# A spectral and LoRA tower: folds and scaled LoRA rows transposed by DMA instead of TensorE

## The chip, the cores and the metric

One core of one Trainium2 chip. The metric is the device time of one execution in microseconds (us). Engines: TensorE (PE, with PEld for its weight loads), VectorE (DVE), ScalarE (ACT), GpSimd (POOL), SyncE (SP).

## What is computed

A 64 x 128 x 1024 tensor h is made from state-space parameters (the kernel function). For each of the 64 channels c (128 rows of 1024 values):

```python
h = tok(log_dt, Lambda, x)                       # 64 x 128 x 1024
a = layernorm(h)
corr = irfft(|rfft(a)|^2)
weights, delay = top_k(corr, 6)
h = h + sum_k softmax(weights)[k] * roll(a, -delay[k])
y = layernorm(h)
coeffs = softmax((mean_rows(y) @ Wq.T) @ keys.T / sqrt(128))
h = h + y @ W_org.T + sum_e coeffs[e] * (y @ down[e]) @ up[e]
```

with 8 experts e of rank 64, so 512 LoRA columns.

## The kernel before

The stage `generate` makes the rows of h and stores them to k_rows. The stage `tower` then handles one channel (128 rows) per step. Each engine runs its own list of operations per step, written out by hand in the function `step(r, u)`; the helper `upto` makes the engine wait on a semaphore for a given channel, `has` says whether the channel exists, and `steps` runs step numbers -3 to 64, of which 2 to 59 are in a loop of two. In step i the engines work on channels i - 1 to i + 4 at once: an engine never passes an operation of its list whose wait is open.

All large products are in float16 pairs: a float32 operand is split into a high part (a ScalarE copy that rounds) and a low part (a VectorE subtraction), and each product is three passes (`PASSES`). In the text, a base chunk is 128 columns of the input against W: 3 passes x 2 halves = 6 matmuls of 512 columns; there are 8, and 4 LoRA chunks of 6 more.

What happens to a channel, with its names and lines:

- kt is loaded (SP, L736), its mean and variance are taken (`stats` on kt, VectorE, L957), rstd on POOL (L796, L798), xn is the normalized row (ScalarE, L859). SP stores kt twice to k_twice (L752), so that a rolled row is one run.
- xn is folded by symmetry into fo, four parts of 256: odd on POOL (L802, L814, L815), even on VectorE (L1027 to L1034). TensorE transposes fo in 8 blocks into PSUM tr (L1117), ScalarE and VectorE take the high and low part foT (L838, L978), and `forward` multiplies by the transform (L1103) into fe.
- sq is fe squared (ScalarE, L868), pw its sum of two halves (POOL, L808); it is transposed (4 blocks), split into pT (L876, L930), and `backward` (L1111) gives the correlation: osb (L890), cb (L1039, L1040). VectorE finds the three largest lags of one half, mirrors them and gets lags and values (L1042 to L1067), ScalarE their exponentials (L829), VectorE the weights wf (L962 to L968).
- POOL adds the row bases (L787) and issues five gathers of 512 KB out of k_twice into gb (L790). ScalarE starts x2 with the weighted row of kb (L851), VectorE adds the five gathers (L1009).
- x2 is normalized into x2n (stats2 on VectorE, L818 and L820 on POOL, L886 on ScalarE), transposed in 8 blocks into tr, split into xT (L896, L1049). xsum, xkq and sc (L942, L946, L949) are its row sum against the keys, and a matmul with mean_of (L1141) gives mean.
- `down_product` makes hps (L1079), VectorE scales it by the softmax into hs (L991), TensorE transposes hs in 4 blocks, and it is split into hT (L872, L926). `base` (L1086) and `lora_up` (L1094) sum up in acc, and VectorE writes acc + x2 back to x2 (L938), which SP stores (L739).

TensorE's order in step i: down_product(i), transposes of fo(i+2), mean(i), base chunks 0 to 2, forward(i+2), base 3 and 4, transposes of hs(i), transposes of pw(i+2), base 5 to 7, backward(i+2), LoRA chunks 0 and 1, transposes of x2n(i+1), LoRA chunks 2 and 3. VectorE's: write-back of i - 1, xsum to sc(i), stats of kt(i+3), weights(i+1), softmax(i), low part of foT(i+2), hs(i), four gather sums(i+1), low parts of hT(i) and pT(i+2), the fifth sum, stats2(i+1), even fold(i+3), cb and the search(i+2), low part of xT(i+1), lags and values(i+2). The transposes share tr, so each set waits until the one before it was read.

## Time and profile before

| | us |
|---|---|
| median of 3 runs | 2171.18 (2170.71 to 2171.68) |
| the profiled execution | 2169.25 |
| its span | 2167.4 |
| TensorE busy | 1928.2 (89%) |
| VectorE busy | 1853.5 (86%) |
| ScalarE busy | 796.6 (37%) |
| POOL busy | 828.6 (38%) |

The tower runs from about 275 us on; before it is `generate`. In a timeline a row is: start in us, length in us, engine, line, operation, output <- input, shapes, how many in a row; in brackets the idle time of the engine before it and what ended it. Lengths of neighbours can overlap, as operations are pipelined; the pitch is from start to start. In a costliest group there are the total busy us and the mean ns of one, then the idle time before them. In the windows: length, then busy us (and number of instructions) of PE, PEld, DVE, ACT and POOL, TensorE's granted clock as a share of full speed, the DMA rings' busy share, and GB/s. A DMA issue group ends with the us from issue to landing.

### The profile page before, as it was taken

How to read it: one execution, taken by the hardware profiler on the slowest of the kernel's cores; microseconds unless marked ns; L12 is line 12 of the kernel's file. 1: busy time of each engine (PE TensorE's matmuls, PEld its weight loads, DVE VectorE, ACT ScalarE, POOL GpSimd, SP SyncE). 2: the span in 40 equal slices, each digit the busy share in tenths (PEclk: the TensorE clock that was granted, in tenths of full speed). 3: DMA queues.
4: the chain of work that ended last, by engine and by line, in shares of the span. 5: the costliest groups of instructions: out<-in, count | busy, mean ns of one | idle time of the engine just before them, and what ended most of it. 6: DMA issues, size and time to landing. Idle time of an engine off the chain costs nothing.

```text
span 2167.4 us, 32865 instructions
## 1 busy us (share of the span) xinstructions
PE 1928.2 (89%) x10644; PEld 1115.5 (51%) x10644; DVE 1853.5 (86%) x3587; ACT 796.6 (37%) x1435; POOL 828.6 (38%) x913
## 2 busy tenths in 40 slices
PE   0467537999999999999999999999999999999998
PEld 0455423555555555555555555555555555555553
DVE  8999758888888888888888888888888888888874
ACT  6699832332333323333233332233323333233321
POOL 3000042444444444444444444444444444444431
PEclk9999858999999999999999999999999999999999
DMA  5277764555555545555555545555555555555542
GB/s 217 86 217 230 208 237 165 185 190 188 174 194 192 173 177 177 181 194 191 187 174 194 188 168 181 180 183 194 184 185 183 194 186 170 180 180 185 184 156 78
DMA packets 120071, 394.80 MB, mean 182 GB/s; under 512 B 12272, under 2 KB 12656, under 8 KB 119920
## 3 DMA queue, kind: packets, MB, share of 16 engines
q1 hardware_dynamic: 73968, 226.73, 29.3%
q0 software_dynamic: 46080, 167.79, 24.2%
q8 instruction: 11, 0.18, 0.0%
q14 instruction: 12, 0.10, 0.0%
HBM read 260.25 MB, written 134.22 MB: 182 GB/s over the span
## 4 chain that ended last, share of the span: by engine, by line
PE 31%; DVE 28%; DVEq 11%; issue 6%; POOL 5%; ACT 4%; DMA 2%; POOLq 0%; ACTq 0%
DVE x L1009 11%; PE acc L1086 11%; PE hps L1079 7%; PE acc L1094 4%; PE fe L1103 4%; PE tr L1117 3%; POOL pw L808 3%; DVEq L1011 2%; DVE st L914 2%; DVE x L938 2%; DVEq L916 2%; DMA gb<-k_twice,idx 2%; DVEq L1052 2%; DVE foT L978 2%; PE fe L1111 2%
## 5 line engine op out<-in xcount | busy, mean ns | idle before, releaser
L1086 PE MATMUL acc<-w,xT 128*128 128x512 f16 x3072 | 693.8, 379 | 0.0
L1009 DVE SCALAR_TENSOR_TENSOR x<-gb,wfac,x 128x1024 f32<-128x1024 f32 x320 | 521.3, 1629 | 27.8 <-DMA gb<-k_twice,idx 14.0
L1086 PEld LDWEIGHTS acc<-w,xT 128*128 128x128 f16 x3072 | 301.0, 99 | 320.0
L790 POOL DMA_INDIRECT gb<-k_twice,idx x320 | 307.8, 962 | 154.2 <-issue 154.2
L1094 PE MATMUL acc<-u,hT 128*128 128x512 f16 x1536 | 352.2, 379 | 1.9 <-DVE u L1022 1.0
L1079 PE MATMUL hps<-d,xT 128*128 128x512 f16 x1536 | 344.7, 381 | 9.9 <-DVE xT L1049 9.9
L1079 PEld LDWEIGHTS hps<-d,xT 128*128 128x128 f16 x1536 | 145.7, 98 | 204.0 <-DVE xT L1049 33.5
L1094 PEld LDWEIGHTS acc<-u,hT 128*128 128x128 f16 x1536 | 149.9, 98 | 156.6 <-DVE hT L926 1.4
L886 ACT ACTIVATE x2n<-x,n 128x1024 f32<-128x1024 f32 x64 | 79.4, 1240 | 382.2 <-POOL n L820 382.2
L582 PE MATMUL ps_k<-wav,wp 128*128 128x256 f32 x512 | 130.6, 419 | 77.9 <-DVE wp L566 77.9
L1103 PE MATMUL fe<-fwd,foT 128*128 128x256 f16 x1536 | 181.5, 276 | 10.4 <-DVE foT L978 9.7
L787 POOL TENSOR_TENSOR idx<-lag,rowbase 128x5 uint32<-128x5 uint32 x64 | 12.3, 193 | 448.3 <-DVEq L1067 448.3
L1103 PEld LDWEIGHTS fe<-fwd,foT 128*128 128x128 f16 x1536 | 149.3, 99 | 50.6 <-issue 14.6
L838 ACT ACTIVATE foT<-tr 128x1024 f16<-128x1024 f32 x64 | 65.5, 1023 | 271.2 <-PE tr L1117 271.2
L582 PEld LDWEIGHTS ps_k<-wav,wp 128*128 128x128 f32 x512 | 107.2, 212 | 101.0 <-ACT kst L522 54.0
L808 POOL TENSOR_TENSOR pw<-sq 128x512 f32<-128x512 f32 x64 | 113.3, 1771 | 78.9 <-ACT sq L868 78.9
L802 POOL TENSOR_TENSOR odd<-xn 128x511 f32<-128x511 f32 x64 | 98.9, 1545 | 99.4 <-ACT xn L859 99.4
L818 POOL TENSOR_TENSOR n<-c,mhalf 128x1 f32<-128x1 f32 x64 | 35.2, 550 | 250.3 <-DVEq L921 250.3
L531 ACT ACTIVATE pr<-wb,s2b 128x64 f32<-128x64 f32 x512 | 123.8, 335 | 14.8 <-DVE s2b L548 14.8
L814 POOL TENSOR_TENSOR fo<-odd 128x256 f32<-128x256 f32 x64 | 107.3, 1677 | 0.1
L938 DVE SCALAR_TENSOR_TENSOR x<-acc,scale,x 128x1024 f32<-128x1024 f32 x64 | 82.1, 1284 | 27.9 <-issue 16.2
L1111 PE MATMUL fe<-inv,pT 128*128 128x258 f16 x768 | 97.8, 277 | 8.5 <-DVE pT L930 8.5
(186 smaller groups left out, 2609.0 us busy)
## 6 DMA issues: line engine op xcount, KB each, us to landing
k_twice<-kt SPq DMA_DIRECT2D x128, 512.0 KB, 3.5
k_rows<-kst SPq DMA_DIRECT2D x64, 512.0 KB, 6.4
kt<-k_rows SPq DMA_DIRECT2D x64, 512.0 KB, 3.2
kb<-k_rows SPq DMA_DIRECT2D x64, 512.0 KB, 6.4
out<-x SPq DMA_DIRECT2D x64, 512.0 KB, 3.3
gb<-k_twice,idx POOLq DMA_INDIRECT x320, 7.2
wa<-in_w_re SPq DMA_DIRECT2D x16, 256.0 KB, 2.8
wb<-in_w_im SPq DMA_DIRECT2D x16, 256.0 KB, 3.0
```

Source lines behind the costliest of these rows:

```text
L531: last = nc.scalar.activation(pr[:, u, j, k], wb[:, u, j], ACT.Copy, scale=s2b[:, u, j, k:k + 1])
L582: last = nc.tensor.matmul(ps[:, j, q * PART:(q + 1) * PART], wp[:, u, j, 2 * q:2 * q + 2].rearrange("p a c -> p (a c)"), wav[:, u, j], sta ...
L790: G.indirect_dma_start(gb[:, s], None, twice[(u + 1) % 2], bass.IndirectOffsetOnAxis(ap=idx[:, s:s + 1], axis=0)).then_inc(gathered[s], 16)
L808: G.tensor_tensor(pw[:, :], sq[:, 0], sq[:, 1], ALU.add).then_inc(S["p_ready"], 1)
L814: G.tensor_tensor(fo[:, a, 2], lo, hi, ALU.subtract).then_inc(S["fold_odd"], 1)
L938: stt(x2[:, t], acc[:, :, :].rearrange("p a b -> p (a b)"), scale[:, 3:4], x2[:, t], ALU.mult, ALU.add).then_inc(S["out_ready"], 1)
L1009: last = stt(x2[:, t], gb[:, s], wf[:, t, s:s + 1], x2[:, t], ALU.mult, ALU.add)
L1079: m = mm(hps[:, :], x[:, a, c], d16[:, b, c], start=first, stop=last)
L1086: m = mm(acc[:, o], x[:, a, c], w16[:, b, c, o * 512:(o + 1) * 512], start=c == 0 and (a, b) == (0, 0), stop=False, skip_group_check=True)
L1094: m = mm(acc[:, o], hT[:, a, c], u16[:, b, c, o * 512:(o + 1) * 512], start=False, stop=c == RC - 1 and a == 1, skip_group_check=True)
L1103: m = mm(fe[:, part // 2, (part % 2) * Q:(part % 2 + 1) * Q], foT[:, a, 2 * part + c], fwd[:, b, 2 * part + c], start=c == 0 and (a, b) == ...
L1111: m = mm(fe[:, part, 0:MS], pT[:, a, 2 * part + c], inv[:, b, 2 * part + c], start=c == 0 and (a, b) == (0, 0), stop=c == 1 and a == 1)
```

## The change

- The transposes of fo and of hs leave TensorE. fo is split first into fh, and hs into hh (float16, high part by ScalarE, low part by VectorE, both from SBUF), and one transposing DMA each on SP's queue writes foT (16 blocks, 512 KB) and hT (8 blocks, 256 KB).
- ScalarE also gets the mean and variance of kt (`rows`, two sweeps with an accumulator, for channel i + 4 in step i), hs in eight pieces of 64 columns with a scale per row, and xT in eight pieces of 128 columns whose accumulators are xsum. The first product of the sum is put in a buffer of its own, part_sum.
- VectorE gets pw from POOL, loses xsum's reduction, the stats of kt and hs, and works out lags and weights with predicated copies; the gathers share three weights.
- POOL issues the gathers of channel i + 2 at the end of step i, without the addition for idx.
- TensorE waits for sc and multiplies mean ahead of the down product; base chunks are cut 2, 2 and 4.
- up has a staging buffer of its own, and the low parts of w and u are made in step -2.

Indentation is cut by twelve in what follows, and blank lines are left out.

Buffers:

```diff
-fo = sb("fo", [P, 2, 4, Q])
+fo = sb("fo", [P, 4, Q])
+fh = sb("fh", [P, 2, 4 * Q], F16)
+part_sum = sb("part_sum", [P, L])
+hh = sb("hh", [P, 2, ER], F16)
```

SyncE in a step, and ahead of the steps:

```diff
-    if has(r, u, 2):
-        if has(r, u, 1):
-            sp.wait_ge(S["acc0_done"], gone_need)
-        sp.dma_start(kb[:, :], k_rows[bass.ds(row2, H), :]).then_inc(base_loaded[t2], 16)
+    if has(r, u, 0):
+        sp.wait_ge(S["h_lo"], h_need)
+        sp.sem_inc(source_ready, 1)
+        sp.dma_start(hT[:, :, :, :].rearrange("p a c h -> p (a c) h"),
+                     hh[:, :, :].rearrange("p a f -> p (a f)"), transpose=True).then_inc(S["h_turned"], 16)
+    if has(r, u, 3):
+        sp.wait_ge(S["fold_lo"], fold_need)
+        sp.sem_inc(source_ready, 1)
+        sp.dma_start(foT[:, :, :, :].rearrange("p a c h -> p (a c) h"),
+                     fh[:, :, :].rearrange("p a f -> p (a f)"), transpose=True).then_inc(S["fold_turned"], 16)
     if has(r, u, 3):
         for copy in range(2):
...
             else:
                 sp.wait_ge(k_loaded[t3], 16 * ((2 * r + u + 3) // 2 + 1))
             sp.dma_start(copies[t3][copy], kt[:, t3]).then_inc(doubled[t3], 16)
+    if has(r, u, 3):
+        if has(r, u, 2):
+            sp.wait_ge(S["acc0_done"], init_need)
+        sp.dma_start(kb[:, :], k_rows[bass.ds(row3, H), :]).then_inc(base_loaded[t3], 16)
```

```diff
+sp.dma_start(half[:, :, :], w_chunks[:, WH:IC]).then_inc(half_loaded, 16)
 step(-2, 1)
-sp.dma_start(half[:, :, :], w_chunks[:, WH:IC]).then_inc(half_loaded, 16)
-step(-1, 0)
-step(-1, 1)
-sp.wait_ge(w_lo, 1)
-sp.dma_start(half[:, :, :], up.rearrange("(c p) o -> p c o", p=P)).then_inc(half_loaded, 16)
-steps(sp, step, FIRST + 3)
+sp.dma_start(up_st[:, :, :], up.rearrange("(c p) o -> p c o", p=P)).then_inc(up_loaded, 16)
+steps(sp, step, FIRST + 1)
```

POOL (the removed lines are its old order of the same operations, the sum pw and the addition idx):

```diff
+def scale1(r, u, off):
+    a = (u + off) % 2
+    upto(pool, "stats1", r, u, off)
+    upto(pool, "kept1", r, u, off - 2)
+    G.tensor_tensor(n1[:, a, 0:1], c1[:, a, 0:1], mhalf[:, :], ALU.pow).then_inc(S["rstd1"], 1)
+    upto(pool, "rstd1", r, u, off)
+    G.tensor_tensor(n1[:, a, 1:2], c1[:, a, 1:2], n1[:, a, 0:1], ALU.mult).then_inc(S["norm1"], 1)
 def step(r, u):
+    if at(r, u, FIRST):
+        scale1(r, u, 3)
     if has(r, u, 3):
         upto(pool, "xn_ready", r, u, 3)
         G.tensor_tensor(odd[:, 1:HALF], xn[:, 1:HALF], xn[:, L - 1:HALF:-1], ALU.subtract)\
             .then_inc(S["fold_odd1"], 1)
         upto(pool, "fold_odd1", r, u, 3)
+        upto(pool, "fold_lo", r, u, 2)
         lo, hi = odd[:, 1:Q + 1], odd[:, HALF - 1:Q - 1:-1]
+        G.tensor_tensor(fo[:, 2], lo, hi, ALU.subtract).then_inc(S["fold_odd"], 1)
+        G.tensor_tensor(fo[:, 3], lo, hi, ALU.add).then_inc(S["fold_odd"], 1)
...
+    if has(r, u, 4):
+        scale1(r, u, 4)
+    if has(r, u, 2):
+        if at(r, u, -2):
+            pool.wait_ge(down_lo, 1)
+        dma_upto(pool, doubled, r, u, 2, 32)
+        upto(pool, "x2_ready", r, u, 1)
+        upto(pool, "vals_ready", r, u, 2)
+        pool.sem_inc(may_gather, 1)
+        for s in range(GATHERS):
+            G.indirect_dma_start(gb[:, s], None, twice[u % 2],
+                                 bass.IndirectOffsetOnAxis(ap=lag[:, s:s + 1], axis=0)).then_inc(gathered[s], 16)
```

ScalarE (removed: foT's and hT's high parts out of tr, the one-piece xT, and the old places of what stands here as added):

```diff
+def rows(r, u, off):
+    a = (u + off) % 2
+    dma_upto(act, k_loaded, r, u, off)
+    A(swept[:, :], kt[:, a], ACT.Copy, accum_out=rows1[:, 0:1]).then_inc(S["row_sum"], 1)
+    upto(act, "row_sum", r, u, off)
+    A(c1[:, a, 1:2], rows1[:, 0:1], ACT.Copy, scale=-1.0 / L).then_inc(S["mean1"], 1)
+    upto(act, "mean1", r, u, off)
+    A(swept[:, :], kt[:, a], ACT.Square, bias=c1[:, a, 1:2], accum_out=rows1[:, 1:2])\
+        .then_inc(S["row_squares"], 1)
+    upto(act, "row_squares", r, u, off)
+    A(c1[:, a, 0:1], rows1[:, 1:2], ACT.Identity, scale=1.0 / L, bias=eps[:, :]).then_inc(S["stats1"], 1)
+act.wait_ge(const_ready, 5)
 def step(r, u):
+    if at(r, u, FIRST):
+        rows(r, u, 3)
+    if has(r, u, 3):
+        a = (u + 3) % 2
+        upto(act, "norm1", r, u, 3)
+        upto(act, "fold_even", r, u, 2)
+        upto(act, "fold_odd1", r, u, 2)
+        A(xn[:, :], kt[:, a], ACT.Identity, scale=n1[:, a, 0:1], bias=n1[:, a, 1:2]).then_inc(S["xn_ready"], 1)
     if has(r, u, 0):
         upto(act, "smax_done", r, u, 0)
         A(ex8[:, :], mean[:, :], ACT.Exp, scale=SCORE, bias=soft[:, 1:2],
           accum_out=soft[:, 2:3]).then_inc(S["sexp_done"], 1)
     if has(r, u, 3):
+        upto(act, "fold_turned", r, u, 2, 16)
+        upto(act, "fold_odd", r, u, 3, 2)
+        upto(act, "even_folded", r, u, 3)
+        A(fh[:, 0], fo[:, :, :].rearrange("p a b -> p (a b)"), ACT.Copy).then_inc(S["fold_hi"], 1)
+    if has(r, u, 0):
+        upto(act, "h_lo", r, u, -1)
+        upto(act, "coef_ready", r, u, 0)
+        upto(act, "down_done", r, u, 0)
+        for e in range(E):
+            last = A(hs[:, e * R:(e + 1) * R], hps[:, e * R:(e + 1) * R], ACT.Copy, scale=coef[:, e:e + 1])
+        last.then_inc(S["hs_ready"], 1)
+        upto(act, "h_turned", r, u, -1, 16)
+        upto(act, "hs_ready", r, u, 0)
+        A(hh[:, 0], hs[:, :], ACT.Copy).then_inc(S["h_hi"], 1)
     if has(r, u, 2):
         upto(act, "p_ready", r, u, 1)
         upto(act, "f_done", r, u, 2)
         A(sq[:, :, :], fe[:, :, :], ACT.Square, scale=1.0 / 32).then_inc(S["sq_done"], 1)
     if has(r, u, 2):
         upto(act, "i_done", r, u, 1)
         upto(act, "t2_done", r, u, 2)
         A(pT[:, 0].rearrange("p c h -> p (c h)"), tr[:, 0], ACT.Copy).then_inc(S["pT_hi"], 1)
+    if has(r, u, 2):
+        upto(act, "corr_done", r, u, 1)
+        upto(act, "i_done", r, u, 2)
+        A(osb[:, :], fe[:, 1, 0:M], ACT.Copy).then_inc(S["o_copied"], 1)
+    if has(r, u, 4):
+        rows(r, u, 4)
...
     if has(r, u, 1):
         upto(act, "norm2", r, u, 1)
...
         t = (u + 1) % 2
         A(x2n[:, :], x2[:, t], ACT.Identity, scale=n2[:, 0:1], bias=n2[:, 1:2]).then_inc(S["x2n_ready"], 1)
     if has(r, u, 2):
+        upto(act, "vals_ready", r, u, 2)
+        A(e4[:, :], pick[:, 1], ACT.Exp, bias=nv0[:, :], accum_out=wsum[:, 0:1]).then_inc(S["wexp_done"], 1)
     if has(r, u, 1):
         t = (u + 1) % 2
         upto(act, "base_done", r, u, -1)
         upto(act, "t3_done", r, u, 1)
+        upto(act, "sc_ready", r, u, 0)
+        for b in range(2):
+            for c in range(4 * b, 4 * b + 4):
+                last = A(xT[:, t, 0, c], tr[:, b, (c % 4) * P:(c % 4 + 1) * P], ACT.Copy,
+                         accum_out=xsum[:, c:c + 1])
+            last.then_inc(S["xT_hi"], 1)
+    if has(r, u, 2):
+        t = u % 2
+        upto(act, "x2_ready", r, u, 1)
+        upto(act, "wf_ready", r, u, 2)
+        dma_upto(act, base_loaded, r, u, 2)
+        A(part_sum[:, :], kb[:, :], ACT.Identity, scale=wf[:, t, 3:4], bias=wf[:, t, 4:5])\
+            .then_inc(S["acc0_done"], 1)
```

VectorE (removed: `xsum`'s reduction, `stats` of kt, the low parts of foT and hT, hs, the gather sum in one loop, and the old calculation of the lags and weights):

```diff
+def gather_sum(r, u, s):
+    t = (u + 1) % 2
+    weight = wf[:, t, s % MIRRORED:s % MIRRORED + 1]
+    if isinstance(r, int):
+        dve.wait_ge(gathered[s], 16 * (2 * r + u + 2))
+    else:
+        dve.wait_ge(gathered[s], r * 32 + 16 * (u + 2))
+    if s < GATHERS - 1:
+        stt(part_sum[:, :], gb[:, s], weight, part_sum[:, :], ALU.mult, ALU.add)
+        dve.drain()
+    else:
+        dma_upto(dve, out_stored, r, u, -1)
+        stt(x2[:, t], gb[:, s], weight, part_sum[:, :], ALU.mult, ALU.add)\
+            .then_inc(S["x2_ready"], 1)
 def step(r, u):
     if has(r, u, -1):
...
             ALU.mult, ALU.add).then_inc(S["out_ready"], 1)
     if has(r, u, 0):
         upto(dve, "mean_done", r, u, 0)
         V.tensor_reduce(soft[:, 0:1], mean[:, :], axis=AX, op=ALU.max)
         dve.drain()
         ts(soft[:, 1:2], soft[:, 0:1], -SCORE).then_inc(S["smax_done"], 1)
     if has(r, u, 3):
         upto(dve, "xn_ready", r, u, 3)
         V.tensor_tensor(evn[:, 1:HALF], xn[:, 1:HALF], xn[:, L - 1:HALF:-1], ALU.add)
         V.tensor_copy(evn[:, 0:HALF + 1:HALF], xn[:, 0:HALF + 1:HALF])
         dve.drain().then_inc(S["fold_even"], 1)
         lo, hi = evn[:, 0:Q], evn[:, HALF:Q:-1]
+        V.tensor_tensor(fo[:, 0], lo, hi, ALU.add)
+        V.tensor_tensor(fo[:, 1], lo, hi, ALU.subtract).then_inc(S["even_folded"], 1)
+    if has(r, u, 0):
+        upto(dve, "sexp_done", r, u, 0)
+        V.reciprocal(soft[:, 3:4], soft[:, 2:3])
+        dve.drain()
+        ts(coef[:, :], ex8[:, :], soft[:, 3:4]).then_inc(S["coef_ready"], 1)
+    if has(r, u, 1):
+        upto(dve, "acc0_done", r, u, 1)
+        for s in range(0, 4):
+            gather_sum(r, u, s)
+    if has(r, u, 0):
+        upto(dve, "h_hi", r, u, 0)
+        V.tensor_tensor(hh[:, 1], hs[:, :], hh[:, 0], ALU.subtract).then_inc(S["h_lo"], 1)
+    if has(r, u, 2):
+        upto(dve, "t2_done", r, u, 1)
+        upto(dve, "sq_done", r, u, 2)
+        V.tensor_tensor(pw[:, :], sq[:, 0], sq[:, 1], ALU.add).then_inc(S["p_ready"], 1)
+        V.tensor_copy(nk[:, :], n1[:, u % 2]).then_inc(S["kept1"], 1)
+    if has(r, u, 3):
+        upto(dve, "fold_hi", r, u, 3)
+        V.tensor_tensor(fh[:, 1], fo[:, :, :].rearrange("p a b -> p (a b)"), fh[:, 0], ALU.subtract)\
+            .then_inc(S["fold_lo"], 1)
+    if has(r, u, 2):
+        upto(dve, "pT_hi", r, u, 2)
+        V.tensor_tensor(pT[:, 1].rearrange("p c h -> p (c h)"), tr[:, 0],
+                        pT[:, 0].rearrange("p c h -> p (c h)"), ALU.subtract).then_inc(S["pT_lo"], 1)
+    if has(r, u, 1):
+        gather_sum(r, u, 4)
+    if has(r, u, 1):
+        dve.drain()
+        stats(x2[:, (u + 1) % 2], st2, mv2, c2, "stats2")
     if has(r, u, 2):
         upto(dve, "o_copied", r, u, 2)
         V.tensor_tensor(cb[:, 0:M], fe[:, 0, 0:M], osb[:, :], ALU.add)
         V.tensor_tensor(cb[:, HALF:Q:-1], fe[:, 0, 0:Q], osb[:, 0:Q], ALU.subtract)
         dve.drain().then_inc(S["corr_done"], 1)
+        V.max(best[:, 1], cb[:, 1:HALF + 1])
+        dve.drain()
+        V.max_index(i8[:, :], best[:, 1], cb[:, 1:HALF + 1])
+        V.tensor_copy(pick[:, 1, 0:3], best[:, 1, 0:3])
+        V.tensor_copy(pick[:, 1, 3:4], cb[:, 0:1])
+        ts(nv0[:, :], cb[:, 0:1], -1.0)
+        dve.drain()
...
+        ts(lag[:, 3:5], pick[:, 0, 0:2], -1.0, rowbase[:, 1:2], ALU.mult, ALU.add)
+        dve.drain()
+        ts(lag[:, 0:3], pick[:, 0, 0:3], rowbase[:, 0:1], None, ALU.add)
+        dve.drain().then_inc(S["vals_ready"], 1)
+    if has(r, u, 2):
+        t = u % 2
+        upto(dve, "wexp_done", r, u, 2)
...
+        dve.drain().then_inc(S["wf_ready"], 1)
...
     if has(r, u, 1):
         t = (u + 1) % 2
+        for b in range(2):
+            upto(dve, "xT_hi", r, u, 1, 2, 1 - b)
+            V.tensor_tensor(xT[:, t, 1, 4 * b:4 * b + 4].rearrange("p c h -> p (c h)"), tr[:, b],
+                            xT[:, t, 0, 4 * b:4 * b + 4].rearrange("p c h -> p (c h)"), ALU.subtract)\
+                .then_inc(S["xT_lo"], 1)
+        V.tensor_tensor(xkq[:, :, :], kq[:, :, :].rearrange("p c e -> p e c"),
+                        xsum[:, :].unsqueeze(1).broadcast_to([P, E, IC]), ALU.mult)
+        dve.drain()
+        upto(dve, "mean_done", r, u, 0)
+        V.tensor_reduce(sc[:, :], xkq[:, :, :], axis=AX, op=ALU.add).then_inc(S["sc_ready"], 1)
```

TensorE (removed: both transposes, the old places of mean, forward and backward, and the old chunk ranges 0 to 3, 3 to 5 and 5 to 8):

```diff
     if has(r, u, 0):
         upto(pe, "hs_ready", r, u, -1)
+        upto(pe, "sc_ready", r, u, 0)
+        mm(mean[:, :], mean_of[:, :], sc[:, :], start=True, stop=True).then_inc(S["mean_done"], 1)
+        upto(pe, "xT_lo", r, u, 0, 2)
         down_product(x).then_inc(S["down_done"], 1)
     if has(r, u, 2):
+        upto(pe, "corr_done", r, u, 1)
+        upto(pe, "fold_turned", r, u, 2, 16)
+        forward().then_inc(S["f_done"], 1)
     if has(r, u, 0):
         upto(pe, "out_ready", r, u, -1)
+        base(x, range(0, TURN_AT))
     if has(r, u, 2):
+        upto(pe, "pT_lo", r, u, 1)
+        upto(pe, "p_ready", r, u, 2)
+        transposes(tr[:, 0], pw[:, :], 4).then_inc(S["t2_done"], 1)
+    if has(r, u, 0):
+        base(x, range(TURN_AT, BACK_AT))
+    if has(r, u, 2):
+        upto(pe, "sq_done", r, u, 2)
+        upto(pe, "pT_lo", r, u, 2)
+        backward().then_inc(S["i_done"], 1)
     if at(r, u, 0):
         pe.wait_ge(w_lo, 1)
     if has(r, u, 0):
+        base(x, range(BACK_AT, IC)).then_inc(S["base_done"], 1)
     if has(r, u, 0):
+        if at(r, u, 0):
+            pe.wait_ge(up_lo, 1)
+        upto(pe, "h_turned", r, u, 0, 16)
+        lora_up(range(0, ROW_AT))
     if has(r, u, 1):
         upto(pe, "x2n_ready", r, u, 1)
         if has(r, u, 2):
             upto(pe, "pT_lo", r, u, 2)
         if has(r, u, 0):
+            upto(pe, "xT_lo", r, u, 0, 2)
         transposes(tr_flat, x2n[:, :], 8).then_inc(S["t3_done"], 1)
     if has(r, u, 0):
+        lora_up(range(ROW_AT, RC)).then_inc(S["acc_done"], 1)
+TURN_AT, BACK_AT, ROW_AT = 2, 4, 2
```

## Rows read from the trace of the kernel before

**Rows 1.** Busy time by engine in a window of 600 us of the tower.
```profile
1000.00:1600.00 600.00, 584.98 (x3326) 328.01 (x3324) 524.95 (x1116) 184.63 (x273) 265.35 (x294) 1.00 0.53 184
```

**Rows 2.** Line view of L938, and its last but one in the timeline.
```profile
L938 DVE SCALAR_TENSOR_TENSOR x<-acc,scale,x x62: 1282/1284/1285, 404.8 to 2141.7; 128x1024 f32<-128x1024 f32 x62
...
2117.04 1.28 DVE L938 SCALAR_TENSOR_TENSOR x<-acc,scale,x 128x1024 f32<-128x1024 f32 x1
```

**Rows 3.** The chain that ended last, shares by engine.
```profile
PE 31%; DVE 28%; DVEq 11%; issue 6%; POOL 5%; ACT 4%; DMA 2%; POOLq 0%; ACTq 0%
```

**Rows 4.** Timeline of one step: TensorE, and xT on ScalarE and VectorE.
```profile
1200.36 1.02 ACT L896 ACTIVATE xT<-tr 128x1024 f16<-128x1024 f32 x1 [1.42 <-PE tr L1117]
...
1201.42 1.22 DVE L1049 TENSOR_TENSOR xT<-tr,xT 128x1024 f16<-128x1024 f32 x1
...
1202.70 5.35 PE L1079 MATMUL hps<-d,xT 128*128 128x512 f16 x24
...
1207.89 1.04 PE L1117 MATMUL tr<-ident,fo 128*128 128x128 f32 x8
...
1208.76 0.29 PE L1141 MATMUL mean<-sc,mean_of 128*128 128x8 f32 x2
...
1208.91 4.04 PE L1086 MATMUL acc<-w,xT 128*128 128x512 f16 x18
...
1212.98 2.79 PE L1103 MATMUL fe<-fwd,foT 128*128 128x256 f16 x24
...
1215.61 2.75 PE L1086 MATMUL acc<-w,xT 128*128 128x512 f16 x12
...
1218.20 0.60 PE L1117 MATMUL tr<-ident,hs 128*128 128x128 f32 x4
...
1219.07 4.05 PE L1086 MATMUL acc<-w,xT 128*128 128x512 f16 x18
...
1222.96 1.49 PE L1111 MATMUL fe<-inv,pT 128*128 128x258 f16 x12
...
1224.28 2.75 PE L1094 MATMUL acc<-u,hT 128*128 128x512 f16 x12
```

**Rows 5.** ScalarE: four rows of the timeline, one costliest group.
```profile
36.04 0.20 ACT L267 ACTIVATE kq<-ps_kq 128x64 f32<-128x64 f32 x1
...
1211.71 0.27 ACT L843 ACTIVATE ex<-mean,soft 128x8 f32<-128x8 f32 x1 [1.72 <-DVE soft L905]
...
1211.87 0.19 ACT L843 ACTIVATION_READ_ACCUMULATOR ex<-mean,soft 128x1 f32 x1
1211.96 1.23 ACT L851 ACTIVATE x<-kb,wfac 128x1024 f32<-128x1024 f32 x1
...
L531 ACT ACTIVATE pr<-wb,s2b 128x64 f32<-128x64 f32 x512 | 123.8, 335 | 14.8 <-DVE s2b L548 14.8
```

**Rows 6.** Timeline of the same step, VectorE from xkq to sc.
```profile
1207.29 0.27 DVE L946 TENSOR_TENSOR xkq<-kq,xsum 128x64 f32<-128x64 f32 x1
1207.63 0.22 DVE L949 TENSOR_REDUCE sc<-xkq 128x8 f32<-128x64 f32 x1
```

**Rows 7.** Timeline, same step: VectorE's gather sums and POOL's folds.
```profile
1213.73 7.35 DVE L1009 SCALAR_TENSOR_TENSOR x<-gb,wfac,x 128x1024 f32<-128x1024 f32 x4
...
1214.40 1.73 POOL L802 TENSOR_TENSOR odd<-xn 128x511 f32<-128x511 f32 x1 [1.75 <-ACT xn L859]
...
1218.30 1.71 POOL L814 TENSOR_TENSOR fo<-odd 128x256 f32<-128x256 f32 x1
...
1222.37 1.27 DVE L1009 SCALAR_TENSOR_TENSOR x<-gb,wfac,x 128x1024 f32<-128x1024 f32 x1
```

**Rows 8.** A gather's issue in the timeline, and two DMA issue groups.
```profile
1208.32 0.95 POOL L790 DMA_INDIRECT gb<-k_twice,idx  x1 [0.31 <-issue]
...
k_twice<-kt SPq DMA_DIRECT2D x128, 512.0 KB, 3.5
...
gb<-k_twice,idx POOLq DMA_INDIRECT x320, 7.2
```

293 lines of the change are left out of this document (71 added, 222 removed).

## The prediction

> **What bounds it now.** I read the windows first: over 600 us of the tower TensorE is busy 584.98 us, VectorE 524.95, ScalarE 184.63, and the granted clock is 1.00 [rows 1]. So TensorE looks like the bound, with VectorE close. Second, the length of a step: the write-back of acc stands 62 times from 404.8 to 2141.7 us, and the one before the last starts at 2117.04 [rows 2]; 60 steps take 1712.2 us, **28.54 us a step**. Third, the chain that ended last: 31% TensorE, 28% VectorE, 11% VectorE's queue [rows 3]. It changes engines all the time, so a step is a ring of handovers with TensorE's work in it. What such a ring gives back must be read on one step's timeline.
>
> **TensorE's work in a step**, from start to start where it doesn't wait [rows 4]: down product 5.19, transposes of fo 0.87, mean 0.15, twelve base or LoRA products 2.59 (so 3.89 for eighteen), forward 2.63, transposes of hs and pw together 0.87, backward 1.32. With 48 base and 24 LoRA products (15.54) and the 8 transposes of x2n at 0.87 this is 5.19 + 0.87 + 0.15 + 15.54 + 2.63 + 0.87 + 1.32 + 0.87 = 27.44 us; the other 1.10 us of a step are waits.
>
> **What the change removes from it.** The 8 transposes of fo (0.87) and the 4 of hs (0.44) go to the DMA rings: 27.44 - 1.31 = **26.13 us**. Break-even is therefore a wait of 2.41 us a step. All else is about which handovers are then late.
>
> **Wait 1, in front of the down product.** Before, from ScalarE's start on the transposed x2n to the down product are 1202.70 - 1200.36 = 2.34 us: one copy of 1.02, one subtraction of 1.22 and the handovers [rows 4]; two LoRA chunks (2.59) just cover them. After, ScalarE makes xT in eight pieces of 128 columns, each with a read of the accumulator, to get xsum, and TensorE waits for sc and multiplies mean before the down product. One piece: 64 columns from PSUM take 0.20, and 1024 take 1.02, so 0.85 ns a column and 0.26 for 128 [rows 4, 5]. The accumulator's read starts before the piece has ended: the Exp of 8 columns with its read is followed by the next activation after 1211.96 - 1211.71 = 0.25 us [rows 5]. Lower bound 0.25 a piece; upper 0.25 + 120 x 0.85 ns = 0.35. I take 0.27, nearer to the lower, as the Exp also reads a bias and the pieces don't. Then 8 x 0.27 = 2.16, end of the last read 0.1, the second half's subtraction 0.61 (half of 1.22), xkq to sc 0.34 and sc 0.22 [rows 6], mean 0.15 and three handovers of some 0.08 (an estimate from 1201.38 to 1201.42 and 1202.64 to 1202.70, with the read of sc): 3.82 us. Less the cover of 2.59 is **1.23 us of waiting** (1.1 with 0.25 a piece, 1.9 with 0.35). VectorE's 1024-column reduction for xsum goes, but it was not on this path.
>
> **Wait 2, for the transposes of pw.** Count from the start D of the down product. f_done is at 5.19 + 2.63 = 7.8; TensorE gets to the transposes of pw after two base chunks, at 10.4. ScalarE stands in between with more to do than before, in this order: after xT come part_sum and xn (1.23 each, 0.1 overlapped [rows 5]), so xn ends about D + 0.8. POOL needs 1.73 for odd and 1.71 for each half of fo, beside VectorE's two-input work [rows 7]: D + 6.0. Then fh's high part 1.23: 7.3. hs in eight pieces of 64 with a pointer scale at 123.8 / 512 = 0.24 us [rows 5]: 9.2. hh's high part 0.7 (estimate, half of 1.23 and a start): 9.9. sq 1.02: 10.9. pw, moved from POOL to VectorE, 0.7 (half of a 1.27 us operation and a start): 11.6. That is a wait of 1.2 us as the upper bound. Lower bound 0: if POOL is quick, hs starts at down_done, D + 5.3, and p_ready is at 9.7. I take 0.8, nearer the upper, because POOL's rows in the steady step are the slow ones.
>
> **What costs nothing, and its cover.** VectorE loses the reduction, the statistics of kt, hs and the subtraction out of PSUM and gets pw and two subtractions from SBUF; its own four gather sums took 7.35 us beside POOL where one alone takes 1.27 [rows 7], and POOL gives up pw. VectorE is busy 524.95 / 600 x 28.54 = 25.0 us of a step before, and it loses more than it gets, so its own work stays under 26 us. ScalarE's new sweeps over kt (two of 1.23 and small ones, 3.5 us) come after osb: x2n is then out at about D + 21 where TensorE asks at D + 23.5. If that cover went, every further us would show. The indices are ready at the end of the step instead of at the start of the next; POOL issues a gather every 0.95 + 0.31 = 1.26 us [rows 8], so the five are issued by D + 27 and land before their sums. The wait that stands in SP's queue is new: for h_lo, then fold_lo, with both copies of k_twice and kb behind them. h_lo is at about D + 10.5, fold_lo at 12.6, and the copies waited for x2_ready anyway (about D + 14.8); kb is now late in the queue, but is needed at the end of the next step. The transfers are 256 KB and 512 KB; 512 KB rows here need 3.5 us (plain) or 7.2 us (gather) to landing [rows 8]. hT is asked for at D + 21, foT at D + 33, so they have 10 and 20 us: cost 0. The rings go from 0.53 busy [rows 1] by 0.75 MB on the 5.25 MB of a step (184 GB/s x 28.54 us) to about 0.61.
>
> The Trainium skill speaks on both sides of this. "VectorE: DVE Perf Modes", section The three transpose paths, has 1309 ns for one 128 x 128 block by the crossbar DMA and 390 ns on TensorE; as an estimate 24 blocks in a row would be 31 us a step, more than the step, and the change would lose. "Advanced Engine Details and Errata", section X-Bar Transpose (TRN2), says that such transfers run about as fast as plain ones, by which the sum stays as it is. No row of this trace decides between them.
>
> **Head and tail.** The low halves of w and u leave the first two steps (each as much as four 1024-column subtractions of 1.22 us [rows 4], 4.9 us), but the first fold now waits behind two loads of 2 MB in SP's rings and ScalarE's sweeps. I take 0, with 8 us either way.
>
> **Sum.** 26.13 + 1.23 + 0.8 = 28.16 us a step, 0.38 less than now; over the 61 steps that rows 2 span that is -23 us, on 2169.25 us of the profiled execution (span 2167.4) 2146. The median of the three runs is 2171.18, 1.9 above it: **2148 us**. Bounds: 26.13 + 1.1 + 0 = 27.2 gives -80, 2091; 26.13 + 1.9 + 1.2 = 29.2 gives +42, 2213, and 8 more with the head.
>
> **Rivals.**
> *Ring of handovers, slower.* ScalarE's row of jobs ahead of sq and its eight-piece xT are both at their upper bounds (3.1 us together, against the break-even of 2.41): 2213 us, up to 2225 with the head. For it: ScalarE now stands three times in the ring, and each job is in a fixed order behind POOL's folds. Against it: ScalarE is busy only 184.63 of 600 us [rows 1], so it catches up after each burst. It decides from 2.41 us of waits a step on.
> *Transfers in blocks, slower.* If each 128 x 128 block is a piece of work of its own on SP's queue at the 1.26 us that POOL needs for a gather [rows 8], 24 blocks are 30.2 us a step, more than 28.54: +1.7 x 61 = +101, 2273 us. It binds from 1.19 us a block for both together, and for hT alone from 10 us to landing. For it: no such transfer is in this trace. Against it: 512 KB of any kind lands in 7.2 us.
> *Waits just eat it, no change.* 2.3 to 2.5 us of waits: within 4 us of 2171.
> *Both waits hidden.* If sq is never late and pieces are short, 2091 us.
>
> **Chances.** A measurement of this kernel can tell 0.2% (4.3 us). Forecast 0.46, both hidden 0.07: faster 0.53. No change 0.09. Ring at its upper bounds 0.25, transfers in blocks 0.13: slower 0.38. The range takes in the bounds of both waits and of the head, 2092 to 2225; outside are the block transfers and some of the fully hidden case, 2 in 10. The forecast's own range is 2110 to 2165.
>
> **What would show it.** TensorE: no transposes of fo and hs; the pieces of xT at 0.25 to 0.35 us with 8 reads; from the last transpose of x2n to the down product 3.8 us, a gap of some 1.2 us in front of mean; a gap of 0 to 1.2 in front of the transposes of pw, released by VectorE's pw, itself behind sq. VectorE no longer full. SP: h_turned landed before the base chunks end. I am wrong if TensorE waits for h_turned or fold_turned, if x2n is late (ScalarE's sweeps then hold it), if the gathers land late on fuller rings, or if the step is not near 28.2 us.

## The result, and the profile after

The changed kernel takes **2185.98 us** (median of 4 runs, 2184.56 to 2186.77) where the kernel before takes 2171.43 beside it (2170.71 to 2172.81): 1.0065 times the time, 95% interval 1.0048 to 1.0083. It is slower by 14.6 us; 2148 was forecast.

The window of 600 us in the tower (busy us of PE, PE's weight loads, DVE, ACT and POOL, then clock, DMA share, GB/s), and the line view of the write-back of acc, L990 now:

```profile
1000.00:1600.00 600.00, 557.15 (x3058) 300.20 (x3057) 465.39 (x1050) 301.80 (x878) 194.64 (x252) 1.00 0.66 210
```

```profile
L990 DVE SCALAR_TENSOR_TENSOR x<-acc,scale,x x64: 1273/1276/1284, 391.5 to 2180.5; 128x1024 f32<-128x1024 f32 x64
```

Against [rows 1] TensorE is down from 584.98 to 557.15 us and VectorE from 524.95 to 465.39, with the clock at 1.00 as before. All three computing engines have room, and yet no step got shorter. In the kernel before, the line view without its stretch has the same 64 write-backs:

```profile
L938 DVE SCALAR_TENSOR_TENSOR x<-acc,scale,x x64: 1282/1284/1285, 375.9 to 2163.0; 128x1024 f32<-128x1024 f32 x64
```

These two rows split the difference of the two profiled executions (2186.77 and 2169.25 us, 17.5 apart where the medians are 14.6 apart). 63 steps take 1787.1 us before (28.37 each) and 1789.0 after (28.40): **+1.9 us** in the whole tower. The first write-back comes at 391.5 instead of 375.9: **+15.6 us** in the head. What lies behind the last one is 2167.4 - 2163.0 = 4.4 and 2185.0 - 2180.5 = 4.5: +0.1. Together 17.6, which is the difference of the spans. These means take in the shorter steps at both ends. In the steady part, the write-backs between 450 and 2060 us, a step is (2032.7 - 462.6) / 55 = 28.55 us before and (2051.6 - 448.9) / 56 = 28.62 after.

**One step.** TensorE in the timeline of after (start, us, what it did, and in brackets the idle time ahead of it with what ended it):

```profile
1201.22 2.75 PE L1120 MATMUL acc<-w,xT 128*128 128x512 f16 x12
1204.97 0.66 PE L1151 MATMUL tr<-ident,pw 128*128 128x128 f32 x4 [1.00 <-DVE pw L1023]
1205.46 2.75 PE L1120 MATMUL acc<-w,xT 128*128 128x512 f16 x12
...
1217.15 1.04 PE L1151 MATMUL tr<-ident,x2n 128*128 128x128 f32 x8
1218.02 2.75 PE L1128 MATMUL acc<-u,hT 128*128 128x512 f16 x12
1221.70 0.39 PE L1164 MATMUL mean<-sc,mean_of 128*128 128x8 f32 x2 [0.92 <-DVE sc L1101]
1221.94 5.34 PE L1113 MATMUL hps<-d,xT 128*128 128x512 f16 x24
```

The transposes of fo and hs of [rows 4] are gone. Counted from start to start, wait 1 is 1221.70 - 1218.02 - 2.59 = 1.09 us and wait 2 is 1204.97 - 1201.22 - 2.59 = 1.16; four transposes that start after a wait take 0.49 instead of 0.43, and mean 0.24 instead of 0.15. So a step is 26.13 of work, 0.15 for those two starts and 2.25 of waits: 28.53. The waits of the whole steady part, 450 to 2060 us (us in total, times, longest), say the same:

```profile
PE tr L1151 <- DVE pw L1023: 59.9, 56, 1.1
PE mean L1164 <- DVE sc L1101: 54.1, 56, 1.0
```

**Ahead of mean.** The first and the last of the eight pieces of xT, the first piece's read, and VectorE behind them:

```profile
1218.27 0.28 ACT L936 ACTIVATE xT<-tr 128x128 f16<-128x128 f32 x1 [3.42 <-issue]
1218.45 0.20 ACT L936 ACTIVATION_READ_ACCUMULATOR xT<-tr 128x1 f32 x1
...
1220.04 0.32 ACT L936 ACTIVATE xT<-tr 128x128 f16<-128x128 f32 x1
```

```profile
1220.48 0.69 DVE L1094 TENSOR_TENSOR xT<-tr,xT 128x512 f16<-128x512 f32 x1 [0.34 <-ACT xT L936]
1221.09 0.26 DVE L1097 TENSOR_TENSOR xkq<-kq,xsum 128x64 f32<-128x64 f32 x1
1221.42 0.22 DVE L1101 TENSOR_REDUCE sc<-xkq 128x8 f32<-128x64 f32 x1
```

A piece with its read comes every 0.25 us ((1220.04 - 1218.27) / 7), and from the first piece to the down product 1221.94 - 1218.27 = 3.67 us pass.

**Ahead of pw's transposes.** ScalarE and VectorE in the same step:

```profile
1201.48 1.03 ACT L896 ACTIVATE sq<-fe 128x1024 f32<-128x1024 f32 x1
```

```profile
1203.62 0.69 DVE L1018 TENSOR_TENSOR hh<-hs,hh 128x512 f16<-128x512 f32 x1
1204.23 0.68 DVE L1023 TENSOR_TENSOR pw<-sq 128x512 f32<-128x512 f32 x1
```

sq ended at 1202.51. pw started 1.72 us later, since it stood in VectorE's queue behind four gather sums and the low half of the scaled rows. ScalarE did not hold it. The step after this one shows the sums and the squares whole:

```profile
1226.85 5.36 DVE L978 SCALAR_TENSOR_TENSOR part_sum<-gb,wfac,part_sum 128x1024 f32<-128x1024 f32 x4
...
1230.00 1.02 ACT L896 ACTIVATE sq<-fe 128x1024 f32<-128x1024 f32 x1
```

sq ends there 1231.02 - 1221.94 = 9.1 us after the start of the down product. TensorE could take the transposes of pw 10.4 us after it.

**The transfers.** DMA queue and issues after (packets, MB, share of 16 engines; then the median us to landing), and the queue before:

```profile
q1 hardware_dynamic: 274672, 277.07, 40.7%
...
foT<-fh SPq DMA_TRANSPOSE x64, 4.3
hT<-hh SPq DMA_TRANSPOSE x64, 3.1
```

```profile
q1 hardware_dynamic: 73968, 226.73, 29.3%
```

hT has landed 3.1 us after its issue and foT 4.3 after, and in the steady part TensorE never waits for either.

**The head.** TensorE's first down product started at 340.89 before and at 363.18 after. ScalarE and VectorE ahead of it, after and then before:

```profile
318.22 3.69 ACT L915 ACTIVATE w<-half,scale 128x4096 f16<-128x4096 f32 x1
321.82 3.69 ACT L917 ACTIVATE u<-up_st,scale 128x4096 f16<-128x4096 f32 x1
325.53 1.28 ACT L927 ACT_TABLE_LOAD   x1
326.83 0.30 ACT L927 ACTIVATE e<-pick,nv 128x4 f32<-128x4 f32 x1
```

```profile
328.54 4.48 DVE L1086 SCALAR_TENSOR_TENSOR w<-half,scale,w 128x4096 f16<-128x4096 f32 x1
332.94 5.49 DVE L1089 SCALAR_TENSOR_TENSOR u<-up_st,scale,u 128x4096 f16<-128x4096 f32 x1
...
340.97 5.37 DVE L978 SCALAR_TENSOR_TENSOR part_sum<-gb,wfac,part_sum 128x1024 f32<-128x1024 f32 x4
```

```profile
310.20 0.30 ACT L829 ACTIVATE e<-val,nv 128x6 f32<-128x6 f32 x1 [2.77 <-DVEq L1067]
```

```profile
316.85 1.28 DVE L1009 SCALAR_TENSOR_TENSOR x<-gb,wfac,x 128x1024 f32<-128x1024 f32 x1 [2.16 <-DMA gb<-k_twice,idx]
```

The first tile's exponential e waits behind the high halves of w and u on ScalarE, and its gather sums behind their low halves on VectorE: they start 16.6 us and 24.1 us later than before. These halves are not all of it. VectorE had the first tile's lags out at 319.46, which is already 9.3 us after the start of the exponential before. The second tile, the down weights d and the first tile's squares, after and then before:

```profile
292.13 1.06 ACT L848 ACTIVATE swept<-kt 128x1024 f16<-128x1024 f32 x1 [4.65 <-DMA kt<-k_rows]
...
298.75 4.48 DVE L1082 SCALAR_TENSOR_TENSOR d<-gb,scale,d 128x4096 f16<-128x4096 f32 x1 [10.01 <-ACT d L911]
...
307.88 1.01 ACT L896 ACTIVATE sq<-fe 128x1024 f32<-128x1024 f32 x1
```

```profile
295.07 1.02 ACT L868 ACTIVATE sq<-fe 128x1024 f32<-128x1024 f32 x1 [0.35 <-PE fe L1103]
```

The second tile is now loaded behind half of w and is first used at 292.13, where VectorE had it at 287.05 before. The two halves of d (3.69 and 4.48 us) come next on ScalarE and VectorE, and then the second tile's fold. In both engines' new lists that fold stands ahead of the first tile's squares and pw, so the squares start 12.8 us later. TensorE's first forward also waits once for a transposing transfer and starts at 294.34 instead of 290.60.

6.7 of the 22.3 us at the first down product come back by the first write-back. Step 0 no longer holds u's low half (four pieces, 4.87 us at 364.10 before); the rest of the 6.7 has no row of its own.

### The profile page after: what moved, and what is told of

Its sections match the earlier page's. It is cut to its first block, busy times and chain, and to the rows that moved or that the text cites. A ratio compares the mean times of both kernels' runs of the same rounds, so it can differ in the third digit from the quotient of the medians.

```text
span 2185.0 us, 33128 instructions
## 1 busy us (share of the span) xinstructions
PE 1850.9 (85%) x9876; PEld 1037.6 (47%) x9876; DVE 1679.4 (77%) x3392; ACT 1158.2 (53%) x3291; POOL 621.3 (28%) x787
## 3 DMA queue, kind: packets, MB, share of 16 engines
q1 hardware_dynamic: 274672, 277.07, 40.7%
## 4 chain that ended last, share of the span: by engine, by line
PE 31%; DVE 28%; issue 14%; ACT 7%; DVEq 6%; DMA 1%; ACTq 0%; SPq 0%
PE acc L1120 23%; DVE part_sum L978 14%; ACT xT L936 6%; PE fe L1145 4%; DVE evn L1000 4%; DVE fo L1005 2%; PE tr L1151 2%; DVE xT L1094 2%; DVEq L1002 2%; DVE pw L1023 2%; DVE x L990 2%; DVEq L996 2%; PE hps L1113 1%; DVEq L1010 1%; DMA kt<-k_rows 1%
## 5 line engine op out<-in xcount | busy, mean ns | idle before, releaser
L838 POOL DMA_INDIRECT gb<-k_twice,lag x320 | 307.0, 959 | 178.5 <-DVEq L1064 99.3
L978 DVE SCALAR_TENSOR_TENSOR part_sum<-gb,wfac,part_sum 128x1024 f32<-128x1024 f32 x256 | 328.5, 1283 | 14.3
L1094 DVE TENSOR_TENSOR xT<-tr,xT 128x512 f16<-128x512 f32 x128 | 88.5, 692 | 245.2 <-ACT xT L936 245.2
L936 ACT ACTIVATE xT<-tr 128x128 f16<-128x128 f32 x512 | 133.6, 293 | 221.6 <-issue 211.4
L879 ACT ACTIVATE fh<-fo 128x1024 f16<-128x1024 f32 x64 | 67.7, 1057 | 197.5 <-DVE fo L1006 197.5
L901 ACT ACTIVATE pT<-tr 128x512 f16<-128x512 f32 x64 | 38.2, 597 | 208.3 <-PE tr L1151 208.3
L905 ACT ACTIVATE osb<-fe 128x257 f32<-128x257 f32 x64 | 24.8, 387 | 213.1 <-PE fe L1145 213.1
L1151 PE MATMUL tr<-ident,pw 128*128 128x128 f32 x256 | 42.7, 290 | 102.8 <-DVE pw L1023 102.8
L886 ACT ACTIVATE hs<-hps,coef 128x64 f32<-128x64 f32 x512 | 111.0, 326 | 13.4 <-PE hps L1113 13.3
L936 ACT ACTIVATION_READ_ACCUMULATOR xT<-tr 128x1 f32 x512 | 114.7, 224 | 0.0
```

Source lines behind the costliest of these rows:

```text
L838: G.indirect_dma_start(gb[:, s], None, twice[u % 2], bass.IndirectOffsetOnAxis(ap=lag[:, s:s + 1], axis=0)).then_inc(gathered[s], 16)
L886: last = A(hs[:, e * R:(e + 1) * R], hps[:, e * R:(e + 1) * R], ACT.Copy, scale=coef[:, e:e + 1])
L936: last = A(xT[:, t, 0, c], tr[:, b, (c % 4) * P:(c % 4 + 1) * P], ACT.Copy, accum_out=xsum[:, c:c + 1])
L978: stt(part_sum[:, :], gb[:, s], weight, part_sum[:, :], ALU.mult, ALU.add)
L1094: V.tensor_tensor(xT[:, t, 1, 4 * b:4 * b + 4].rearrange("p c h -> p (c h)"), tr[:, b], xT[:, t, 0, 4 * b:4 * b + 4].rearrange("p c h -> p ...
```

## The experiments

Eleven kernels ran, each timed beside the kernel before, whose medians lie from 2168.87 to 2171.43. "us a step" is from the first write-back to the last, by 63.

| run | us | ratio to before, 95% | first write-back | us a step |
|---|---|---|---|---|
| the change | 2185.98 | 1.0065, 1.0048 to 1.0083 | 391.5 | 28.40 |
| row1 | 2105.17 | 0.9705, 0.9689 to 0.9721 | 389.7 | 27.12 |
| pw3 | 2113.57 | 0.9742, 0.9726 to 0.9758 | 389.5 | 27.27 |
| both | 2075.41 | 0.9565, 0.9549 to 0.9581 | 390.3 | 26.65 |
| halves | 2185.12 | 1.0071, 1.0054 to 1.0088 | 386.0 | 28.47 |
| head | 2173.30 | 1.0008, 0.9999 to 1.0018 | 378.0 | 28.39 |
| both_head | 2063.08 | 0.9502, 0.9486 to 0.9518 | 377.3 | 26.66 |
| both_twice | 2074.53 | 0.9554, 0.9538 to 0.9570 | 388.4 | 26.66 |
| both_hpe | 2080.64 | 0.9579, 0.9563 to 0.9595 | 390.2 | 26.73 |
| best | 2071.46 | 0.9549, 0.9533 to 0.9565 | 377.5 | 26.78 |
| pt_first | 2069.23 | 0.9536, 0.9520 to 0.9552 | 377.2 | 26.74 |
| mean_behind | 2423.51 | 1.1164, 1.1146 to 1.1183 | 395.8 | 32.12 |

**row1: x2n's transposes one LoRA chunk earlier**, so that three chunks cover the way to mean.

```
-            TURN_AT, BACK_AT, ROW_AT = 2, 4, 2
+            TURN_AT, BACK_AT, ROW_AT = 2, 4, 1
```

> The changed kernel with the transposes of x2n one LoRA chunk earlier (one of four chunks before them, three behind; was two and two). Theory A (the step is a ring with two open waits: 1.09 us ahead of mean, made by xT in eight pieces and the way to sc, and 1.16 us ahead of the transposes of pw): the extra chunk covers 1.30 us, so the first wait goes and the step is 0.9 to 1.1 us shorter, 61 steps, 2119 to 2131 us. Theory B (the rings' load, 0.67 busy instead of 0.53, sets the step by late transfers): the wait moves elsewhere, 2180 to 2190. Rival to A: x2n comes only 0.5 us before TensorE asks for it, so TensorE waits there instead and little is won.

2105.17 us, 14 us below the range that I had expected. The waits left in the steady part are one row:

```profile
PE tr L1151 <- DVE pw L1023: 58.2, 58, 1.7
```

Wait 1 is gone from TensorE's time and nothing took its place. It was a real price of the change, and the order of two groups was enough to be rid of it.

**pw3: the fourth gather sum behind pw.**

```
-                    for s in range(0, 4):
+                    for s in range(0, 3):
                         gather_sum(r, u, s)
...
                     V.tensor_copy(nk[:, :], n1[:, u % 2]).then_inc(S["kept1"], 1)
+                if has(r, u, 1):
+                    gather_sum(r, u, 3)
```

> The changed kernel with VectorE's fourth gather sum moved behind hh's low part, pw and nk (three sums ahead instead of four). Theory A: the wait ahead of pw's transposes is VectorE's own queue (sq is ready 1.7 us before pw starts), so 1.34 us less in the queue closes the wait of 1.16: 2113 to 2125 us. Theory C (what the prediction said: ScalarE's row of jobs ends last, sq releases pw): pw can't start before sq, and the wait stays above 0.8 us, 2165 to 2186. Theory B: 2180 to 2190.

2113.57 us, at the fast end of theory A. Had ScalarE's chain to sq held pw, moving a job of VectorE would have given nothing; instead the wait at pw is gone and only this is left:

```profile
PE mean L1166 <- DVE sc L1103: 55.8, 58, 1.0
```

**both: the two together.**

> Both moves together. Theory A: the two waits are independent, so the gains add up: 2.0 to 2.25 us a step, TensorE has no wait left but its 26.3 us of work, 2050 to 2065 us. If another handover then ends last (x2n, gathers, VectorE at 22 of 26.3 us), it is 2070 to 2110. Theory B: 2180 to 2190.

2075.41 us, in the weaker of the two expected ranges. TensorE is then nearly full:

```profile
1000.00:1600.00 600.00, 592.05 (x3262) 320.11 (x3261) 500.67 (x1126) 320.11 (x946) 209.60 (x272) 1.00 0.70 223
```

```profile
PE tr L1153 <- DVE pw L1023: 20.1, 58, 0.7
```

The savings against the change are 80.8, 72.4 and 110.6 us: 43 us less than the sum, of which the 20 us of this row are a part: with TensorE no longer held at mean, it gets to pw earlier and finds VectorE not done. The other half I have not traced; row1 alone gave 1.28 us a step, 0.19 more than the wait that it removed. One thing that works against both is VectorE's first fold of xn, which stands ahead of pw: it takes 0.93 us in row1, 1.47 in pw3 and 1.68 in both (medians; see pt_first).

**halves: the low parts of w and u, and u's high part, spread over steps -1 and 0.**

```
-                    act.wait_ge(up_loaded, 16)
-                    A(u16[:, 0], up_st[:, :, :], ACT.Copy, scale=scale[:, 2:3]).then_inc(up_hi, 1)
...
                     A(part_sum[:, :], kb[:, :], ACT.Identity, scale=wf[:, t, 3:4], bias=wf[:, t, 4:5])\
                         .then_inc(S["acc0_done"], 1)
+                if at(r, u, -1):
+                    act.wait_ge(up_loaded, 16)
+                    A(u16[:, 0], up_st[:, :, :], ACT.Copy, scale=scale[:, 2:3]).then_inc(up_hi, 1)
...
+                if at(r, u, -1):
+                    dve.wait_ge(w_hi, 1)
+                    stt(w16[:, 1, WH:IC], half[:, :, :], scale[:, 0:1], w16[:, 0, WH:IC],
+                        ALU.mult, ALU.subtract).then_inc(w_lo, 1)
                 if has(r, u, 1):
                     gather_sum(r, u, 4)
...
                     stats(x2[:, (u + 1) % 2], st2, mv2, c2, "stats2")
+                if at(r, u, 0):
+                    dve.wait_ge(up_hi, 1)
+                    stt(u16[:, 1], up_st[:, :, :], scale[:, 2:3], u16[:, 0], ALU.mult, ALU.subtract).then_inc(up_lo, 1)
```

The old places of w's and u's low halves, at the end of step -2, are gone with it.

> The changed kernel with the high half of u and the low halves of w and u where the kernel before had them (w's low half in step -1 ahead of the fifth gather sum, u's high half at the end of step -1, its low half in step 0), instead of all in step -2. Theory H (a part of the later first write-back, 391.5 instead of 375.9 us, is these halves: 7.4 us on ScalarE ahead of the exponentials and 10 us on VectorE ahead of the first gather sums): the first down product starts 10 to 15 us earlier, of which some 5 to 9 are given back in steps -1 and 0: first write-back at 383 to 388 us, 2177 to 2182 us in all. Rival: the head is late by SP's order of the loads and by the transposing transfers alone: no change, 2184 to 2188.

2185.12 us: the whole time is in the rival's range, and the miss is mine. The head was not as the rival had it, though. The first down product came at 353.65, 9.5 us earlier, and the first write-back 5.5 us earlier, both near theory H; by the fifth write-back 1.0 us of this was left (505.1 against 506.1), and at the 64th, at 2179.7, 0.8. u's high part now ran at 352.88 on ScalarE, ahead of xn and of the exponential of step 0. I take this for what the first steps paid for the time that step -2 had been spared; no run shows it alone. Shifting the work was not enough.

**head: the halving where the engines idle in the head.**

```
+                if at(r, u, -3):
+                    sp.dma_start(half[:, :, :], w_chunks[:, WH:IC]).then_inc(half_loaded, 16)
+                    sp.dma_start(up_st[:, :, :], up.rearrange("(c p) o -> p c o", p=P)).then_inc(up_loaded, 16)
...
                     A(xn[:, :], kt[:, a], ACT.Identity, scale=n1[:, a, 0:1], bias=n1[:, a, 1:2]).then_inc(S["xn_ready"], 1)
+                if at(r, u, -2):
+
+                    act.wait_ge(half_loaded, 32)
+                    A(w16[:, 0, WH:IC], half[:, :, :], ACT.Copy, scale=scale[:, 0:1]).then_inc(w_hi, 1)
...
+                if at(r, u, -2):
+                    act.wait_ge(up_loaded, 16)
+                    A(u16[:, 0], up_st[:, :, :], ACT.Copy, scale=scale[:, 2:3]).then_inc(up_hi, 1)
...
                                     pT[:, 0].rearrange("p c h -> p (c h)"), ALU.subtract).then_inc(S["pT_lo"], 1)
+                if at(r, u, -2):
+                    dve.wait_ge(w_hi, 1)
+                    stt(w16[:, 1, WH:IC], half[:, :, :], scale[:, 0:1], w16[:, 0, WH:IC],
+                        ALU.mult, ALU.subtract).then_inc(w_lo, 1)
```

The two loads stand in SP's step -3 behind the load of tile 1; u's high half stands behind the pw copy and ahead of osb; and ScalarE takes d's high half ahead of `rows` instead of behind it. The old places are gone.

> The changed kernel, but for the halving of the weights in the head: the loads of the w half and of u are issued right behind the load of the second tile (no longer ahead of it), ScalarE takes the high half of down ahead of the second tile's row statistics, of w behind the normalization of tile 1 and of u behind the pw copy of step -2, and VectorE the low half of w there too, behind pT's; nothing changes in the loop. Theory H (the head's 15.6 us to the first write-back come from what waits behind these halves: kt(1) behind the w half on the ring, the exponential behind 7.4 us on ScalarE, the gather sums behind 4.5 us of w's low half on VectorE): the gather sums of the first tile start 8 to 16 us earlier, the first down product comes some 13 to 18 us earlier, and the whole takes 2167 to 2174. Rival (as with the halves spread over steps -1 to 1, later steps give it back, since something else holds them): the first down product is earlier, but the whole takes 2182 to 2187.

2173.30 us, as theory H had it: 12.7 us less than the change and level with the kernel before. The exponential came at 314.74, the down product at 349.49 and the first write-back at 378.0, with 28.39 us a step as in the change. On ScalarE and VectorE:

```profile
297.01 3.69 ACT L873 ACTIVATE w<-half,scale 128x4096 f16<-128x4096 f32 x1
...
305.56 3.70 ACT L909 ACTIVATE u<-up_st,scale 128x4096 f16<-128x4096 f32 x1
...
314.74 0.30 ACT L929 ACTIVATE e<-pick,nv 128x4 f32<-128x4 f32 x1 [0.87 <-DVEq L1070]
```

```profile
322.58 1.28 DVE L980 SCALAR_TENSOR_TENSOR part_sum<-gb,wfac,part_sum 128x1024 f32<-128x1024 f32 x1
```

So the loss of the change against the kernel before is its head. This kernel moves the loads, d's high half and the halving of w and u, so their shares in the 13 us are not told apart; halves, which left the loads and d where they were, got 5.5 us at the first write-back.

**both_head: this head and both orders.**

> The head of the run before it, on the kernel with both orders (one LoRA chunk ahead of the x2n transposes, three gather sums ahead of pw; 2075.4 before). Theory H: the same 12 to 18 us off, 2057 to 2064. Rival: given back, 2072 to 2077.

2063.08 us, 5.0% faster than the kernel before: the head's 12 us and the steps' 110 add up. It is the fastest kernel of the study.

**both_twice: each transposing transfer sent twice.**

```
                                  hh[...], transpose=True).then_inc(S["h_turned"], 16)
+                    sp.dma_start(h_scratch, hh[...], transpose=True).then_inc(h_again, 16)
...
                                  fh[...], transpose=True).then_inc(S["fold_turned"], 16)
+                        sp.dma_start(fold_scratch, fh[...], transpose=True).then_inc(fold_again, 16)
```

> The kernel with both orders, and each transposing transfer of a step sent twice: the second copy of the LoRA rows and of the fold goes into the staging of u, which nobody reads any more (ScalarE waits for the second copies too before it overwrites the source; tile 0 to 2's folds are not doubled). Theory A (the transposing transfers lie beside other work, on the ring as for their waits): within 4 us of 2075.4, although the DMA share rises from 0.70 to about 0.81 and SP issues 3 us more a step. Theory B (transfers are what the loop's loads and gathers lose by, so that a step pays for them): the gathers land later, the fourth gather sum or pw waits for them, 0.3 us a step and up, 2095 or more.

2074.53 us against 2075.41, theory A. The DMA share rose to 0.86, more than the 0.81 that I had expected, and the landings of hT and foT are within 0.1 us of the single ones:

```profile
q1 hardware_dynamic: 469136, 325.85, 55.2%
...
foT<-fh SPq DMA_TRANSPOSE x64, 4.4
hT<-hh SPq DMA_TRANSPOSE x64, 3.2
```

Doubling the transposing transfers cost this kernel no time that can be told.

**both_hpe: the scaled rows turned by TensorE again**, with the halving behind the turn; the fold still goes by a transfer.

```
-                    sp.dma_start(hT[...], hh[...], transpose=True).then_inc(S["h_turned"], 16)
...
-                    A(hh[:, 0], hs[:, :], ACT.Copy).then_inc(S["h_hi"], 1)
+                    A(hT[:, 0]..., tr[:, 1], ACT.Copy).then_inc(S["h_hi"], 1)
...
+                    transposes(tr[:, 1], hs[:, :], RC).then_inc(S["h_turned"], 1)
                     transposes(tr[:, 0], pw[:, :], 4).then_inc(S["t2_done"], 1)
```

> The kernel with both orders, but the scaled LoRA rows are turned by TensorE again: four float transposes ahead of pw's (0.49 us), ScalarE halves the turned rows behind the pw copy and VectorE takes the low half behind pT's; the halving of the unturned rows (ScalarE 0.63, VectorE 0.42 ahead of pw) and the transfer with 8 blocks are gone. TensorE is busy 592 of 600 us in that kernel, so by the theory that its work now sets the step this costs 0.5 to 0.8 us a step: 2103 to 2127. Rival (the step is set by the handover to pw, which loses the 0.42 of the low half ahead of it and the 0.35 of wait): 2076 to 2095.

2080.64 us, by the rival: 5.2 us more than both. TensorE does 0.44 us more a step, but the wait of 0.35 at pw is gone (0.3 us are left of it in the whole steady part), and TensorE is busy 599.08 of 600 us. The low half no longer stands ahead of pw on VectorE, and four more transposes stand ahead of pw's on TensorE; the run does not tell these two apart. Halving first and turning the scaled rows by a transfer is thus worth little here, once the waits are out of the way: 5 us by the steps of the profiled executions (26.73 against 26.65), 3 us by the two ratios to the kernel before, whose intervals overlap. The fold, the larger part of the change in its title, was not tried on its own.

**best: pw ahead of the low half of the scaled rows.**

```
-                    V.tensor_tensor(hh[:, 1], hs[:, :], hh[:, 0], ALU.subtract)...
                     V.tensor_tensor(pw[:, :], sq[:, 0], sq[:, 1], ALU.add)...
                     V.tensor_copy(nk[:, :], n1[:, u % 2])...
+                    V.tensor_tensor(hh[:, 1], hs[:, :], hh[:, 0], ALU.subtract)...
```

> The kernel with both orders and the new head (2063.1), and VectorE adds pw ahead of the low half of the scaled LoRA rows (0.42 us) instead of behind it. Theory A (the wait of some 0.35 us that TensorE still has ahead of pw's transposes, 58 times, is that low half in front of pw; the LoRA rows have slack): that wait goes, and the time falls by up to 20 us, to 2043 to 2050. Rival (pw is held by ScalarE's squares, which end about where the third sum does, so that nothing is gained, or the wait shows up elsewhere): 2059 to 2065.

2071.46 us: 8.4 us more than both_head, not 13 to 20 less. The wait at pw went as expected, and another came one handover further on:

```profile
PE fe L1150 <- DVE pT L1035: 34.8, 57, 0.6
```

In both_head the backward product starts 1223.38 - 1209.16 = 14.22 us after the down product and pT's low half has ended 0.15 us ahead of it, at 1222.55 + 0.68; here it starts 1227.74 - 1213.43 = 14.31 after. VectorE's queue up to pT's low half holds the same jobs in either order, and now pw, being earlier, also waits 0.16 us for the squares. The wait of 0.35 at pw was slack that a later job of the same queue asked back.

**pt_first: pT's low half ahead of the fold's as well.**

```
-                    V.tensor_tensor(fh[:, 1], fo[...], fh[:, 0], ALU.subtract)...
                     V.tensor_tensor(pT[:, 1]..., tr[:, 0], pT[:, 0]..., ALU.subtract)...
+                    V.tensor_tensor(fh[:, 1], fo[...], fh[:, 0], ALU.subtract)...
```

> The kernel of the run labelled best (both orders, the new head, pw ahead of the low half of the scaled rows; 2071.5), and VectorE takes the low half of the turned pw ahead of the low half of the fold (1.23 us) instead of behind it. In the profile of best TensorE waits 0.61 us a step for that low half, which stood behind the low half of the rows, the fourth gather sum and the fold's low half, with ScalarE's copy long ready. Theory A (each wait is an instruction of VectorE's queue that stands ahead of the one TensorE needs, and two moves together are needed, since pw's earlier start brings the backward product forward): both waits go, TensorE's work of 26.13 and the starts of its groups are left, 2040 to 2052. Rival (a third instruction of VectorE takes its place, the write-back or the correction): 2058 to 2072.

2069.23 us, the rival's range, though by none of the jobs it named. The wait at pT is gone and one of 0.6 us at pw is there again, since VectorE's first fold of xn now takes longer. Its line view in the change, in mean_behind and here:

```profile
L1000 DVE TENSOR_TENSOR evn<-xn x57: 1086/1497/1508, 450.4 to 2053.1; 128x511 f32<-128x511 f32 x57
```

```profile
L1000 DVE TENSOR_TENSOR evn<-xn x50: 690/691/692, 468.8 to 2057.6; 128x511 f32<-128x511 f32 x50
```

```profile
L1002 DVE TENSOR_TENSOR evn<-xn x57: 682/2364/2468, 459.1 to 1967.9; 128x511 f32<-128x511 f32 x57
```

The middle one of the three numbers is the median: 0.69 us where it starts after POOL's fold has ended, 1.50 and 2.36 where both run at once (0.93 in row1, 1.68 in both_head). Why the overlap is the worst in pt_first I can't say: odd starts 2.22 us after the down product there and 1.46 after it in both_head, behind POOL's last gather in either, with xn ready at the same point.

**mean_behind: the mean matmul behind the down product.**

```
-                    upto(pe, "sc_ready", r, u, 0)
-                    mm(mean[:, :], mean_of[:, :], sc[:, :], ...)
                     upto(pe, "xT_lo", r, u, 0, 2)
                     down_product(x).then_inc(S["down_done"], 1)
+                    upto(pe, "sc_ready", r, u, 0)
+                    mm(mean[:, :], mean_of[:, :], sc[:, :], ...)
```

> The changed kernel, but the mean matmul stands behind the down product instead of ahead of it, so TensorE waits ahead of the down product for the halves of xT alone (1220.5 in the profile) and not for sc (1221.4). Theory M (the wait of 1.09 us a step ahead of mean is the price of putting the scores' chain before the product): the wait falls by 0.9 us. But the mean comes 5 us later, and with it the softmax, the scaled rows, the squares behind them on ScalarE, and pw: the coefficients come at about 1229 instead of 1224, while the product ends at 1226.4 instead of 1227.1, so the squares end about 1.7 us later than now, which is just where pw already stands behind four gather sums. So M says: 2130 to 2160, with the wait ahead of pw unchanged or up to 0.5 us longer. Rival (the ring through the softmax takes the place: hs late, pw late by 1 us and more): 2175 to 2200.

2423.51 us, 11.6% slower than the kernel before and far outside both expectations. I had followed the values (mean, softmax, rows, squares, pw) and not the queue:

```profile
1209.31 1.28 DVE L990 SCALAR_TENSOR_TENSOR x<-acc,scale,x 128x1024 f32<-128x1024 f32 x1 [0.26 <-issue]
1214.14 0.17 DVE L995 TENSOR_REDUCE soft<-mean 128x1 f32<-128x8 f32 x1 [3.55 <-PE mean L1166]
...
1214.49 0.69 DVE L1000 TENSOR_TENSOR evn<-xn 128x511 f32<-128x511 f32 x1
```

```profile
1223.29 0.65 PE L1151 MATMUL tr<-ident,pw 128*128 128x128 f32 x4 [3.96 <-DVE pw L1023]
```

The maximum of mean stands first in VectorE's step. With mean 5 us later, VectorE idles 3.55 us ahead of it, and the folds, the four gather sums and pw behind it are all late by that much: TensorE waits 3.96 us at pw. The granted clock of the window from 1000 to 1600 also fell to 0.95, where the change has 1.00, so not all of the 3.7 us a step are that wait. The place of mean in the change, with its 1.1 us ahead of the down product, is by far the cheaper one.

## Why the prediction was wrong

**The sign was lost in the head.** The step that failed is the one on head and tail: "I take 0, with 8 us either way". It measured +15.6 us in the head and +0.1 behind the last write-back. I had named the two loads ahead of the fold without giving them a time, and had not gone through the queues of steps -3 and -2 on ScalarE and VectorE. By the first tile's lags 9.3 us were lost to the second tile's later load, the halves of d and the second tile's fold; behind that 7.4 us of high halves stand ahead of an exponential and 10 us of low halves ahead of the gather sums. What I counted as a gain, the low halves leaving the first two steps, is there (6.7 us at most) and smaller than what they cost where they went. Head shows it: with these jobs elsewhere 12.7 us are gone, and the time is that of the kernel before within what can be told.

**The gain was lost at wait 2.** I had 28.16 us a step against 28.54, and the steps came out even. The step shown takes 28.53, 0.37 more than the sum: 0.36 more at wait 2, 0.15 of starts that I had not counted, and 0.14 less at wait 1.
- TensorE's work, 26.13: right, but for those 0.15 that groups starting after a wait cost.
- Wait 1, 1.23 forecast, 1.09 measured: the mechanism and the size were right. A piece took 0.25 us, the lower end. row1 removed it.
- Wait 2, 0.8 forecast with 1.2 as the upper bound: 1.16. The size was within the bounds; the cause was not the one I gave, so that the size came near is luck. I followed ScalarE's chain to sq and put "pw, itself behind sq"; sq was done 1.72 us before pw began. That chain came out short: POOL's folds, counted at 5.15 us, took 3.1 (1222.79 to 1225.87), and sq ended 9.1 us after the start of the down product where I had 10.9. With 0.7 us for pw this is 9.8, ahead of TensorE at 10.4: by my mechanism the wait would have been 0. What held pw was VectorE's own order, in which the change puts it behind folds, coefficients, four gather sums and a low half. pw3 shows that. For VectorE I had only summed its busy time and found it under a step, which says nothing of when one job's turn comes.
- Waits and starts together are 2.40 us, against a break-even that I had put at 2.41. The rival "Waits just eat it, no change" describes the steps, to 0.03 us a step; the measured time lies beyond it by the head alone. "Ring of handovers, slower" had the right sign and needed more waiting than there was: it gave 2213.

**What held.** "Transfers in blocks, slower" is out: 8 blocks landed in 3.1 us and 16 in 4.3, where it needed 10 us for hT alone, and sending each one twice (both_twice) moved the time by less than 1 us. "VectorE: DVE Perf Modes" of the Trainium skill (The three transpose paths) gives 1309 ns for one block; the 0.39 and 0.27 us a block of these landings are far below it, so that figure can't be multiplied by the number of blocks in one transfer. The rule of "Advanced Engine Details and Errata" (X-Bar Transpose (TRN2)) that they run as fast as plain transfers is nearer: k_twice, a plain 512 KB, lands in 3.7 us here and foT, 512 KB too, in 4.3. But on the rings they look dearer, see below. x2n was not late, the gathers held nothing in the steady part, and TensorE waited for no transposing transfer there; the one wait for foT is in the head.

In numbers: 61 steps at the 0.38 us that I had counted as gained are 23.2 us, the head is 15.6, the steps lost 1.9, the end 0.1: 40.8 between the span forecast (2144) and the one measured (2185.0).

## What to carry to other kernels

Where engines hand work to each other in a ring, write down each engine's queue in program order with a start time for every job; a chain of values and a sum of busy time both miss the job that is ready and has not had its turn (wait 2, mean_behind). A wait on the busiest engine is only worth its length if the next job of the same releaser is not due right behind it: compare both_head and best. And work that is moved out of the loop into the head is put behind the first thing that the tower needs unless its new place is one where that engine idles; 15.6 us of head cost as much as 0.26 us in each of 61 steps.

## What the runs showed that I had not expected

- A transposing transfer seems to hold the rings for longer than its bytes say. This takes the share of all other packets as unchanged, which no run shows by itself. The change moved 50.3 MB more on q1 for 11.4 points more of the 16 engines: 40.7% of 2185.0 us less 29.3% of 2167.4 is 254 us, so 198 GB/s, against 226.73 MB in 635 us, 357 GB/s, for the plain ones. Doubled, 48.8 MB took 55.2% of 2072.5 less 42.6% of the 2073.9 us span of both, 261 us: 187 GB/s. The DMA share of the steady window was 0.66 where I had forecast 0.61. "DMA: Bandwidth & Descriptors" of the Trainium skill (Latency and other measured facts) has 261 GB/s for transposes in one kernel; these traces show less.
- VectorE's 511-column addition of two operands in SBUF takes 0.69 us alone and, by how far they overlap, 0.93 to 2.36 beside POOL's folds. "GPSIMD Engine Reference" of the Trainium skill (Key points) says that the two engines share their way to SBUF and contend when VectorE reads two operands there; the traces agree. An order that moves VectorE against POOL changes the length of its jobs, and in pt_first this ate what the order had won.
- Reading the accumulator after each piece of 128 columns cost no more than the pitch of 0.25 us for both, though the two rows last 0.28 and 0.20: they overlap.
